# Exponentials by bank and weight splitting on GpSimd in the last attention, with normalisation by tile, in a four-layer transformer on eight cores

### What is the reference?

```python
def _layernorm(x, axis=-1, eps=1e-05):
    m = jnp.mean(x, axis=axis, keepdims=True)
    v = jnp.var(x, axis=axis, keepdims=True)
    return (x - m) / jnp.sqrt(v + eps)

# last attention, 32 heads of 8, 8 key/value heads
q = apply_rope((x @ wq.T).reshape(b, s, 32, 8), cos, sin)
k = apply_rope((x @ wk.T).reshape(b, s, 8, 8), cos, sin)
v = (x @ wv.T).reshape(b, s, 8, 8)
k, v = jnp.repeat(k, 4, axis=2), jnp.repeat(v, 4, axis=2)
scores = jnp.einsum('bqhd,bkhd->bhqk', q, k) * scale
attn = jax.nn.softmax(scores, axis=-1)
out = jnp.einsum('bhqk,bkhd->bqhd', attn, v).reshape(b, s, 256) @ wo.T

# last feed-forward: weights looked up in 16 entries
gate = einsum('bsh,oh->bso', x, lut[gate_idx]); up = einsum('bsh,oh->bso', x, lut[up_idx])
ffn = einsum('bsh,oh->bso', silu(gate) * up, lut[down_idx])

x = L0_attn_x                        # (16, 256, 256)
x = _layernorm(x + attention_0(x)); x = _layernorm(x + feed_forward_0(x))
...
x = _layernorm(x + attention_3(x)); x = _layernorm(x + feed_forward_3(x))
```

### What was edited?

In the last attention, each of the two products of transposed scores signals by itself, and the exponentials are taken in two instructions of one bank each; the next pair's product for a bank waits only for that bank's exponentials. The other attention that uses this stage (causal) keeps one instruction for both. The splitting of the last feed-forward's gate and up weights, four pieces of 128x768, moves from ScalarE and VectorE to GpSimd. In every normalisation the sum, statistics, inverse root and normalisation go tile by tile with a signal each, the transposition takes the tiles in turn, and the output is stored by tile.

```diff
@@ -308,6 +308,32 @@
         if slot == slots - 1:
 
             dve.wait_ge(self.lo_done, len(self.pieces))
+
+
+class SplitWeightsBeside(SplitWeights):
+
+
+
+    def round_hi(self, pool, i):
+
+        pool.wait_ge(self.loaded[i % self.RING], 16 * (i // self.RING + 1))
+        pool.tensor_copy(self.pieces[i][1], self.raw_of(i)).then_inc(self.hi_done, 1)
+
+    def rest_lo(self, pool, i):
+
+        pool.wait_ge(self.hi_done, i + 1)
+        pool.tensor_tensor(self.pieces[i][2], self.raw_of(i), f32(self.pieces[i][1]), ALU.subtract).then_inc(self.lo_done, 1)
+
+    def scalar(self, act, slot, slots):
+        pass
+
+    def vector(self, dve, slot, slots):
+        pass
+
+    def gpsimd(self, pool, slot, slots):
+        for i in self.due(slot, slots):
+            self.round_hi(pool, i)
+            self.rest_lo(pool, i)
 
 
 class OpeningWeights(SplitWeights):
@@ -702,39 +728,42 @@
         par = n % 2
 
         wait(dve, self.y_ready, TILES, n, -TILES)
-        if factor is None:
-            dve.tensor_tensor(self.z[:, par], sublayer_out, x_res, ALU.add).then_inc(self.z_ready, 1)
-        else:
-            dve.scalar_tensor_tensor(out=self.z[:, par], in0=sublayer_out, scalar=factor, in1=x_res,
-                                     op0=ALU.mult, op1=ALU.add).then_inc(self.z_ready, 1)
-
-        dve.wait_ge(self.z_ready, n + 1)
         for t in range(TILES):
+            if factor is None:
+                dve.tensor_tensor(self.z[:, par, t], sublayer_out[:, t], x_res[:, t], ALU.add).then_inc(self.z_ready, 1)
+            else:
+                dve.scalar_tensor_tensor(out=self.z[:, par, t], in0=sublayer_out[:, t], scalar=factor, in1=x_res[:, t],
+                                         op0=ALU.mult, op1=ALU.add).then_inc(self.z_ready, 1)
+
+        for t in range(TILES):
+
+            dve.wait_ge(self.z_ready, TILES * n + t + 1)
             dve.bn_stats(self.stats[:, par, t], self.z[:, par, t]).then_inc(self.measured, 1)
 
-        dve.wait_ge(self.measured, 3 * TILES * n + TILES)
+            dve.wait_ge(self.measured, 2 * TILES * n + 2 * t + 1)
+            dve.bn_aggr(self.mean_var[:, par, t], self.stats[:, par, t]).then_inc(self.measured, 1)
+
+    def invert_root(self, pool, n):
+
+        par = n % 2
+
+        wait(pool, self.y_ready, TILES, n, -TILES)
         for t in range(TILES):
-            dve.bn_aggr(self.mean_var[:, par, t], self.stats[:, par, t]).then_inc(self.measured, 2)
-
-    def invert_root(self, pool, n):
+            rstd = self.rstd[:, par, t]
+
+            pool.wait_ge(self.measured, 2 * TILES * n + 2 * (t + 1))
+            pool.tensor_tensor(rstd, self.mean_var[:, par, t, 1:2], self.eps[:, 0:1], ALU.add).then_inc(self.var_eps_ready, 1)
+
+            pool.wait_ge(self.var_eps_ready, TILES * n + t + 1)
+            pool.tensor_tensor(rstd, rstd, self.minus_half[:, 0:1], ALU.pow).then_inc(self.rstd_ready, 1)
+
+    def normalise(self, dve, n):
 
         par = n % 2
 
-        pool.wait_ge(self.measured, 3 * TILES * (n + 1))
-        rstd = self.rstd[:, par, :, 0]
-
-        wait(pool, self.y_ready, TILES, n, -TILES)
-        pool.tensor_tensor(rstd, self.mean_var[:, par, :, 1], self.eps, ALU.add).then_inc(self.var_eps_ready, 1)
-
-        pool.wait_ge(self.var_eps_ready, n + 1)
-        pool.tensor_tensor(rstd, rstd, self.minus_half, ALU.pow).then_inc(self.rstd_ready, 1)
-
-    def normalise(self, dve, n):
-
-        par = n % 2
-
-        dve.wait_ge(self.rstd_ready, n + 1)
         for t in range(TILES):
+
+            dve.wait_ge(self.rstd_ready, TILES * n + t + 1)
             dve.tensor_scalar(self.x_all[:, n % SEQS, t], self.z[:, par, t], self.mean_var[:, par, t, 0:1], self.rstd[:, par, t],
                               ALU.subtract, ALU.mult).then_inc(self.y_ready, 1)
 
@@ -744,8 +773,9 @@
 
     def store(self, sp, n, target, stored):
 
-        self.wait_y(sp, n)
-        sp.dma_start(target, self.x_all[:, n % SEQS]).then_inc(stored, 16)
+        for t in range(TILES):
+            sp.wait_ge(self.y_ready, TILES * n + t + 1)
+            sp.dma_start(target[:, t], self.x_all[:, n % SEQS, t]).then_inc(stored, 16)
 
 
 class Turned:
@@ -759,10 +789,11 @@
 
     def turn(self, pe, n, bank):
 
-        self.norm.wait_y(pe, n)
         s = n % SEQS
-        for c in range(DC):
-            for t in range(TILES):
+        for t in range(TILES):
+
+            pe.wait_ge(self.norm.y_ready, TILES * n + t + 1)
+            for c in range(DC):
                 last = pe.transpose(bank[:, (TILES * c + t) * P:(TILES * c + t + 1) * P], self.x_all[:, s, t, c * P:(c + 1) * P], self.ident)
         last.then_inc(self.turned, 1)
 
@@ -1252,6 +1283,7 @@
     pST = bank(4, 2)
     pV, pT = bank(6), bank(7)
     PAIRS_ALONE = PAIRS if causal else PAIRS - LAG + 1
+    PARTS = 2 if SHARED_KEYS else 1
 
     def home_T(p):
 
@@ -1426,10 +1458,7 @@
                 pe.wait_ge(turn_copied, turn_count["max", s, pair[0][0] // 2])
 
             home = home_T(p)
-            if p < PAIRS_ALONE:
-                wait(pe, probs_ready, 1, p, 0)
-            else:
-                pe.wait_ge(probs_ready, p - 1)
+            before = p - 1 if p < PAIRS_ALONE else p - 2
             if p == PAIRS_ALONE:
 
                 pe.wait_ge(max_ready, PAIRS)
@@ -1437,9 +1466,12 @@
 
                 (b, j), _ = pair
                 for t in range(TILES):
-                    last = pe.matmul(home[:, t].rearrange("p (b q) -> p b q", b=2), alone(s, kv_block(b), j)[:, t * P:(t + 1) * P],
-                                     qT[:, s, b:b + 2], start=True, stop=not causal, skip_group_check=True)
+                    wait(pe, probs_ready, TILES, before, t + 1)
+                    pe.matmul(home[:, t].rearrange("p (b q) -> p b q", b=2), alone(s, kv_block(b), j)[:, t * P:(t + 1) * P],
+                              qT[:, s, b:b + 2], start=True, stop=True, skip_group_check=True).then_inc(scoresT_ready, 1)
+                return
             else:
+                wait(pe, probs_ready, 1, before, 1)
                 for t, (at, start, end) in enumerate(spans_T):
                     for n, (b, j) in enumerate(pair):
                         last = pe.matmul(home[:, n, at:at + end - start], alone(s, kv_block(b), j)[:, t * P:(t + 1) * P], qT[:, s, b, start:end],
@@ -1459,7 +1491,7 @@
                     pe.wait_ge(v_copied, SEQS)
                 wait(pe, quads_copied, 1, n // 2, 0)
 
-            pe.wait_ge(probs_ready, 2 * n + 2)
+            pe.wait_ge(probs_ready, PARTS * (2 * n + 2))
             bank = halves(pV)
             for t, (at, start, end) in enumerate(spans_T):
                 for g, (b, j) in enumerate(four):
@@ -1539,18 +1571,20 @@
             if turn_count[k] == 1:
                 act.wait_ge(set_up, 4)
             if K_TURNS * s + i >= K_RING:
-                act.wait_ge(scoresT_ready, PER_GROUP * (K_TURNS * s + i + 1 - K_RING))
+                act.wait_ge(scoresT_ready, PARTS * PER_GROUP * (K_TURNS * s + i + 1 - K_RING))
             for j in range(0, PER_BLOCK, 2):
                 last = nc.scalar.copy(own_rows(s, i, j), halves(bank_of[k])[SLOT * j:SLOT * (j + 1)])
             last.then_inc(turn_copied, 1)
 
         def exponentials(p):
 
-            act.wait_ge(scoresT_ready, p + 1)
             if p >= PROB_PAIRS:
 
                 act.wait_ge(values_done, (p - PROB_PAIRS) // 2 + 1)
-            nc.scalar.activation(probs[:, p % PROB_PAIRS], home_T(p)[:, :, 0:WIDTH], ACT.Exp, scale=scale).then_inc(probs_ready, 1)
+            for part in range(PARTS):
+                act.wait_ge(scoresT_ready, PARTS * p + part + 1)
+                of = slice(part, part + 1) if PARTS == 2 else slice(0, 2)
+                nc.scalar.activation(probs[:, p % PROB_PAIRS, of], home_T(p)[:, of, 0:WIDTH], ACT.Exp, scale=scale).then_inc(probs_ready, 1)
 
         def copy_quads(n):
 
@@ -2928,7 +2963,7 @@
             half = looked_up[n].shape[1] // 2
             f3_pieces += [(looked_up[n][:, c:c + half], f3[n][:, HI, c:c + half], f3[n][:, LO, c:c + half]) for c in (0, half)]
         a3_mem = Memory(nc, ctx, "a3", None, pool)
-        f3_split = SplitWeights(nc, a3_mem, "f3_split", f3_pieces, after=finished(5), raw=own_shared.take(2, half * looked_up["act"].shape[2]))
+        f3_split = SplitWeightsBeside(nc, a3_mem, "f3_split", f3_pieces, after=finished(5), raw=own_shared.take(2, half * looked_up["act"].shape[2]))
         a3_rooms = heads_rooms("a3", {"qT": (0, 4096), "q_pad": (4096, 4096), "probs": (LOW, 4096), "k_pad": (16384, 1024), "kT": (HIGH, 4096),
                                 "rotated": (18432, 640), "inv_sum": (SMALL, 32), "stackedO": (20480, 1024), "o": (21504, 1024)}, own_shared)
         a3 = heads_stage(nc, a3_mem, 6, turned, norm, bank, f2.leaves, consts, 32, 8, 8, 1 / float(np.sqrt(8)), a3, a3_split, a3_kept["rope"],
```

More of the change, by code:

```diff
@@ L839, in store @@
                 if b == SEQS - 1:
-                    sp.wait_ge(stored, 16 * SEQS)
+                    sp.wait_ge(stored, 16 * SEQS * TILES)
```

(15 more changed lines are left out.)

### Where does the old version spend its time?

The page is one execution under the profiler, slowest core; times in us unless marked ns, Lnnn a source line. Parts: engine busy times, 40 slices in busy tenths (PEclk is TensorE's granted clock), DMA queues, the critical chain, the costliest instruction groups (busy, mean ns, idle before and its releaser), DMA issues.

```text
span 583.5 us, 9259 instructions; the slowest of 8 cores (576.6 to 583.5 us)
## 1 busy us (share of the span) xinstructions
PE 484.3 (83%) x3426; PEld 412.6 (71%) x3426; DVE 428.1 (73%) x777; ACT 300.2 (51%) x541; POOL 178.0 (31%) x167
## 2 busy tenths in 40 slices
PE   2889999879999987897786769797597778998894
PEld 1789999878789975675585648686587644555793
DVE  3587999888558878999557987699856775764543
ACT  2475655536447846797567711020233357667531
POOL 0122130966304472344233368066003200000101
PEclk9999999989999998897878877899699789999998
DMA  8566540000002130231021200010000110200001
GB/s 208 184 163 211 158 122 15 15 15 16 15 0 69 35 100 1 78 86 65 0 59 62 69 32 27 0 56 27 1 25 22 56 27 1 83 1 0 1 1 38
DMA packets 12428, 31.23 MB, mean 54 GB/s; under 512 B 2400, under 2 KB 4832, under 8 KB 12000
## 3 DMA queue, kind: packets, MB, share of 16 engines
q1 hardware_dynamic: 10560, 25.27, 14.8%
q0 software_dynamic: 1536, 4.72, 2.5%
q10 hardware_dynamic: 288, 0.66, 0.5%
HBM read 27.75 MB, written 2.88 MB: 53 GB/s over the span
## 4 chain that ended last, share of the span: by engine, by line
PE 49%; DVE 24%; ACT 14%; issue 9%; DMA 2%; POOL 1%; DVEq 0%; ACTq 0%; POOLq 0%
PE banks L867 6%; PE banks L2355 4%; DVE all_lut_buffers L581 4%; ACT a_probs L1553 3%; PE banks L885 3%; PE banks L2272 3%; PE banks L1468 3%; PE banks L2333 3%; PE banks L2386 3%; PE banks L1852 3%; PE banks L1416 2%; PE banks L1440 2%; PE banks L1389 2%; PE banks L1875 2%; DVE all_shared L1973 2%
## 5 line engine op out<-in xcount | busy, mean ns | idle before, releaser
L602 POOL TENSOR_SCALAR all_lut_bit<-all_lut_buffers 128x384 uint8<-128x384 bf16 (+1 forms) x36 | 44.5, 1235 | 111.8 <-DVE all_lut_buffers L581 77.1
L559 ACT ACTIVATE all_lut_buffers<-all_lut_low_bit,all_lut,all_lut_steps 128x384 f32<-128x384 bf16 x96 | 66.4, 704 | 13.1 <-DVE all_lut_buffers L581 13.1
L581 DVE COPY_PREDICATED all_lut_buffers<-all_lut_bit,all_lut_buffers 128x384 f32<-128x384 uint8 x84 | 61.3, 730 | 1.2
L727 POOL TENSOR_TENSOR all_rstd<-all_mean_var,all_eps 128x2 f32<-128x2 f32 x16 | 3.1, 195 | 188.7 <-DVE all_mean_var L717 183.8
L1553 ACT ACTIVATE a_probs<-banks 128x1024 f32<-128x1024 f32 (+1 forms) x48 | 45.8, 955 | 16.5 <-PE banks L1440 13.1
L1636 DVE TENSOR_REDUCE a_q_pad<-banks 128x4 f32<-128x1024 f32 x32 | 38.6, 1220 | 14.3 <-PE banks L1416 14.2
L867 PE MATMUL banks<-all_xT,f_act 128*128 128x256 f32 x280 | 46.6, 299 | 2.2 <-DVE all_xT L777 2.2
L867 PE MATMUL banks<-all_xT,f_mul 128*128 128x256 f32 x280 | 44.3, 290 | 0.0
L867 PEld LDWEIGHTS banks<-all_xT,f_act 128*128 128x128 f32 x280 | 39.7, 202 | 3.5 <-DVE all_xT L777 3.3
L885 PE MATMUL banks<-f_down,f_h 128*128 128x256 f32 (+2 forms) x184 | 31.9, 303 | 11.5 <-DVE f_h L939 11.5
L1416 PE MATMUL banks<-a_kT,a_qT 128*128 128x512 f32 x96 | 36.6, 455 | 4.0 <-DVE a_q_pad L1634 3.6
(11 more groups left out here) (228 smaller groups left out, 1240.5 us busy)
## 6 DMA issues: line engine op xcount, KB each, us to landing
all_shared<-in_a_q SPq DMA_DIRECT2D x4, 512.0 KB, 11.2
a__26112_54<-in_a_out SPq DMA_DIRECT2D x3, 512.0 KB, 13.0
all_shared<-in_f_act SPq DMA_DIRECT2D x1, 1024.0 KB, 8.1
all_shared<-in_f_mul SPq DMA_DIRECT2D x1, 1024.0 KB, 10.4
all_shared<-in_f_down SPq DMA_DIRECT2D x1, 1024.0 KB, 14.4
a__26112_54<-in_f_act SPq DMA_DIRECT2D x2, 512.0 KB, 8.2
a__26112_54<-in_f_mul SPq DMA_DIRECT2D x2, 512.0 KB, 7.4
a__26112_54<-in_f_down SPq DMA_DIRECT2D x2, 512.0 KB, 5.2
```

The costliest lines, as they stand in the source:

```text
L559: self.nc.scalar.activation(self.leaf(c, v), self.low_bit[:, c % 2], ACT.Identity, scale=self.steps[:, v:v + 1], bias=self.lut[:, 2 * v:2 ...
L581: dve.copy_predicated(to, self.bit[:, c % 2, 3 - bit], of).then_inc(self.merged, 1)
L602: pool.tensor_scalar(to, of, self.THRESHOLDS[k], None, ALU.is_ge).then_inc(self.compared, 1)
```

### How long did it take before?

| what | value |
|---|---|
| time, median of 3 runs | 600.83 us (582.06 to 604.69) |
| profiled execution: time | 585.23 us |
| profiled execution: span of the slowest core | 583.5 us (576.6 to 583.5 over the cores) |
| PE busy | 484.3 us (83%) |
| DVE busy | 428.1 us (73%) |
| ACT busy | 300.2 us (51%) |
| POOL busy | 178.0 us (31%) |
| chain that ended last | PE 49%, DVE 24%, ACT 14%, issue 9%, DMA 2%, POOL 1% |

### What happened to the run time?

New time over old: 0.9916, so faster.

The changed kernel takes 577.85 us (median of 6 runs, 577.73 to 593.17) against 583.12 us (median of 6) for the kernel before, a ratio of 0.9916 with a 95% interval of 0.9899 to 0.9933: about 4.9 us faster, within 2%.

The account below looks back on a forecast made before the run. The prediction took TensorE and ScalarE taking turns to bound the last attention. 4 us gained there and 1 us in the normalisation made 5 us less (0.9%), from 585.23 us profiled and 582.06 us fastest to about 578.5 us, range 572 to 597.

Parts of the forecast that it names:

- the first change: Last attention: half exponentials overlap with products, and weight casts move from ScalarE to GpSimd; 4 us gained.
- the second: Normalisation by tile at eight stage ends: between -2 and +2 us, -1 us likeliest.

### Why the prediction's total came out and three of its terms did not

The time forecast was 578.5 us and the measured one is 577.85 us. The main cause, stated outright: TensorE no longer waits for both banks' exponentials before the next pair's first product. Alone, the exponentials by bank made the kernel 0.9946 of its time, 3.2 us. On cores without a short time at half of TensorE's clock in it, the stretch from the last attention's first to its last exponential fell from 67.15 us to 63.8 us (with the weights still split on ScalarE and VectorE); with the same two instructions per pair but the wait for both banks it was 66.6 us, so 2.8 us of those 3.4 are the wait itself. The normalisation by tile alone gave 0.9959, 2.4 us. The split of the weights on GpSimd alone gave 1.0028, 1.6 us more: it cost.

- *ScalarE and TensorE take turns in the last attention; half exponentials let them overlap, 0.5 us for each of some ten exposed pairs, 5 us before costs.* The mechanism was right: TensorE's weight loads for these products waited 6.3 us on exponentials before and 4.0 after, and the products themselves 3.8 and then 0.3 us. The stretch became 3.4 us shorter, costs included.
- *A half exponential takes 0.59 us, so ScalarE pays 32 x (2 x 0.592 - 1.027) = 5.0 us.* The length was right, 0.599 us, and the cost mis-sized: ScalarE's busy time with the exponentials rose only from 32.8 to 34.7 us. That is less than 64 x 0.599 = 38.3 us, as the two of a pair overlap when they follow each other (1.09 us for two in a row).
- *ScalarE gets 3.3 us of casts back, which stood in the chain's way once or twice; GpSimd has a stage to spare.* This step failed, twice over. With the split moved to GpSimd and nothing else, the stretch of exponentials took 67.05 us against 67.15, so the casts had hardly been in the way: in the chain of the kernel before (core 0) they stand twice, with 0.03 and 0.14 us. With the exponentials by bank it took 63.8 us with the casts on ScalarE and 63.5 us without. And GpSimd did not spread the work over the stage. Nothing but its weights' arrival held it, so it did all four pieces within 12.2 us (464.94 to 477.14) at the stage's start. There the chain runs through VectorE's preparation of keys and queries, and GpSimd held up two of VectorE's subtractions, both in that chain, by 1.33 - 0.23 + 1.04 - 0.42 = 1.7 us. With the whole change, but GpSimd made to wait for the pairs' maxima before each piece, the two took 0.23 and 0.42 us again, the time from the sixth stage's last inverse root to the first exponential fell from 19.64 to 18.27 us (18.33 before the change), and the kernel took 0.9894 of its time before (interval 0.9879 to 0.9908, against 0.9899 to 0.9933 for the change as it stands). Some of these 1.4 us are TensorE's clock; at the same granted clock it is 19.11 us (0.82) against 18.27 us (0.81), 0.8 us. The Trainium skill says of this, in "SBUF — State Buffer", section "Who interferes with whom": "A DVE instruction with two SBUF inputs contends with a GpSimd instruction that reads SBUF". The trace agrees: the two subtractions have both inputs in SBUF; the first ends with GpSimd's subtraction, at 467.76 against 467.68 us, and the second 0.28 us after GpSimd's cast.
- *The normalisation gains only about 1 us: the power that GpSimd takes for the inverse root is mostly fixed in cost, so two in a row put back what splitting VectorE's work saves.* The mechanism was right and the size was not. One tile's power takes 0.55 to 0.62 us against 0.69 for two, and the last normalisation from the residual sum to its end fell only from 3.64 us (575.67 to 579.31) to 3.56. The gain lies behind it, where the forecast looked at transpositions only in passing: the store and the transposition of the first tile begin before the second tile is normalised. From its last residual sum the core ran 7.25 us to its end, not 7.79, and with the store by tile alone 7.49, so the store is worth 0.30 of these 0.54 us. (Counted from the last inverse root the fall is 0.8 us, but with two powers in a row that root comes 0.25 us later.) Timeline of the kernel before, core 0, from the sum at the sixth stage's end to the splitting of the transposed sequence:

```profile
448.45 0.68 DVE L706 TENSOR_TENSOR all_z<-banks,all_x_all 128x512 f32<-128x512 f32 x1
...
451.36 1.26 DVE L738 TENSOR_SCALAR all_x_all<-all_z,all_mean_var,all_rstd 128x256 f32<-128x256 f32 x2 [0.32 <-POOL all_rstd L730]
...
452.77 1.08 PE L766 MATMUL banks<-all_ident,all_x_all 128*128 128x128 f32 x4 [2.06 <-DVE all_x_all L738]
...
454.51 0.69 DVE L777 TENSOR_TENSOR all_xT<-banks,all_xT 128x512 fp32r<-128x512 f32 x1 [0.92 <-ACT all_xT L772]
```

With the normalisation by tile alone, core 0:

```profile
448.37 0.75 DVE L707 TENSOR_TENSOR all_z<-banks,all_x_all 128x256 f32<-128x256 f32 x2
...
451.44 0.41 PE L771 MATMUL banks<-all_ident,all_x_all 128*128 128x128 f32 x2 [0.74 <-DVE all_x_all L741]
...
452.45 0.64 PE L771 MATMUL banks<-all_ident,all_x_all 128*128 128x128 f32 x2 [0.61 <-DVE all_x_all L741]
...
453.74 0.69 DVE L782 TENSOR_TENSOR all_xT<-banks,all_xT 128x512 fp32r<-128x512 f32 x1
```

  From the sum's start to the split's end it is 455.20 - 448.45 = 6.75 us before and 454.43 - 448.37 = 6.06 us after. Half of the transpositions are done before the second tile is normalised. At this place nothing comes of it, though: from that sum to the first exponential it is 21.20 us before and 21.31 us after, at the same granted clock. With the normalisation by tile the chain runs through the rotation of the first sequence's queries and keys instead, which GpSimd does behind the powers, and these end 3.04 us after the sum's start instead of 2.87.

  Where the gain lies shows in the times from one residual sum to the next, on cores at the same granted clock. From an attention's second sum to the first one of the feed-forward behind it, the first layer gained 0.52 us, the third 0.40 and the last 0.39 (16.02 to 15.63 us). Between the two sums of a stage, the second attention and the third feed-forward gained 0.28 and 0.27 us, and the first and second feed-forward lost 0.26 and 0.08. With the end of the core (0.54 gained) and the step into the last attention (0.11 lost) that is about 1.95 us of the 2.4.

So the total came out partly by luck. For the first change about 4 us were predicted and for the second 1; alone they gave 3.2 less 1.6 us and 2.4 us. That makes 4 us, where the whole change gave 4.9; the intervals of the single changes, 1 to 2 us to either side, take in the difference. A gain that was hardly there, the casts', stood against a cost of ScalarE that was put too high, and a cost that was not foreseen, VectorE's hold-up, against a normalisation worth more than forecast. What stays open is the rest of the normalisation's gain: the other stretches differ between the cores of one run by 1 us and more, with the times at half clock.

### What carries over to other kernels?

When two engines take turns over a pair of buffers, look at what the wait names: a wait for half of the pair was worth 2.8 us here, where splitting the instruction without it was worth 0.5. Work moved to a free engine runs as soon as its inputs let it, not where the old engine's order had put it, so give it a wait that keeps it clear of the stretch in which a neighbour is on the chain; here the lack of one cost 1.06 us at the same clock with that move alone, and 0.8 us in the whole change. Before counting busy time taken off an engine as a gain, look whether that time stands in the chain often, not once or twice.

### What did the runs show of the hardware that had not been expected?

- VectorE's subtraction of two SBUF operands, 128x64, took 1.33 us instead of 0.23 beside GpSimd's 1.84 us subtraction of 128x768, while its reductions from a bank kept 1.22 us.
- GpSimd needs 0.82 us to cast 128x768, as ScalarE (0.83 us), but 1.84 us to subtract, where VectorE needs 0.96 us.
- Short times at TensorE's half clock (1.2 GHz) fell at other places from kernel to kernel: one stood among the exponentials on one core of the kernel before, on seven with the normalisation by tile alone, on all eight with the exponentials by bank alone, and on none with the split on GpSimd alone. That shifts of the schedule by under 1 us move them is likely but not shown, since each kernel was traced in one execution. One of them among the exponentials cost 1.54 us before the change there (68.65 against 67.11 us) and 1.3 us after it (65.1 against 63.8 us), as much as half of what either part of the change gained. They have to be looked for, core by core, before a stretch is compared.
